# First attention of a six-layer block: the bias of the query, key and value projection and its dequantisation

## The diff under test

For batches 2 to 7 the bias is put into PSUM as well: the reciprocal of each token's step and the bias are both split into three bf16 pieces, laid out as 48 rows (6 pairs of pieces by 8 batches), and one more matmul per group of columns adds bias divided by step to the accumulation. What is left of the dequantisation, a multiplication by the step, is done by ScalarE in three activations: queries and keys (512 and 256 columns) one period earlier than VectorE did, and values (256 columns) at the start of the period. Batches 0 and 1 are dequantised on VectorE as before. VectorE makes the pieces at the start, ScalarE spreads the pieces of the step in six small activations, and the pieces of the bias go through DRAM. ScalarE's copies of the convolution's results now stand ahead of a normalisation instead of behind it.

```diff
+SUMMED = 2
+PIECES = 6
...
+        scale_pieces = sb("scale_pieces", [P, PIECES, B], BF16)
+        scale_rest = sb("scale_rest", [P, B])
+        bias_cols = sb("bias_cols", [P, 4 * C // P])
+        bias_rest = sb("bias_rest", [P, 4 * C // P])
+        bias_pieces = sb("bias_pieces", [P, 3, 4 * C // P], BF16)
+        bias_dram = nc.dram_tensor("bias_dram", (3, 4 * C), BF16)
+        scale_rows = XT[0:B * PIECES, :, :, :].rearrange("p a k t -> p (a k t)").bitcast(BF16).rearrange("p (b t) -> p b t", b=B)
+        bias_rows = scratch[0:B * PIECES, 6528:7040].bitcast(BF16)
+        assert NTAPS < 384
+        def dequantised(b, whole=True):
+
+            return b + 1 if b < SUMMED else 2 * b - SUMMED + 1 + whole
...
         @block.sync
             sp.dma_start(qkv_w, a["qkv_w"]).then_inc(qkv_in, 16)
+            sp.dma_start(bias_cols[:, :], a["qkv_bias"]).then_inc(w7_in, 16)
             sp.dma_start(qkv_b, rows("qkv_b", 3 * C)).then_inc(qkv_b_in, 16)
...
+            n = 4 * C // P
+            sp.wait_ge(w_made, 2)
+            sp.dma_start(bass.AP(bias_dram, 0, [[n, P], [4 * C, 3], [1, n]]), bias_pieces[:, :, :]).then_inc(w7_in, 16)
+            sp.wait_ge(w7_in, 32)
+            for lo, kinds in ((0, 3), (3, 2), (5, 1)):
+                sp.dma_start(bias_rows[lo * B:(lo + kinds) * B, :], bass.AP(bias_dram, 0, [[4 * C, kinds], [0, B], [1, 4 * C]]))\
+                    .then_inc(w7_in, 16)
             for h in range(2, HS):
                 toeplitz(h)
-            sp.wait_ge(S["A_deq"], B)
+            sp.wait_ge(S["A_deq"], dequantised(B - 1))
             sp.dma_start(gu_w[:, :, :], a["gu_w"]).then_inc(w2_in, 16)
-            sp.wait_ge(S["A_deq"], B)
+            sp.wait_ge(S["A_deq"], dequantised(B - 1))
...
         @block.vector
+            def split_bias():
+                dve.wait_ge(w7_in, 16)
+                dve.tensor_copy(bias_pieces[:, 0, :], bias_cols[:, :])
+                dve.drain()
+                dve.tensor_tensor(bias_rest[:, :], bias_cols[:, :], bias_pieces[:, 0, :], ALU.subtract)
+                dve.drain()
+                dve.tensor_copy(bias_pieces[:, 1, :], bias_rest[:, :])
+                dve.drain()
+                dve.tensor_tensor(bias_pieces[:, 2, :], bias_rest[:, :], bias_pieces[:, 1, :], ALU.subtract).then_inc(w_made, 1)
+
+            def split_scales():
+
+                dve.reciprocal(scale_rest[:, :], x_step[:, :])
+                dve.drain()
+                dve.tensor_copy(scale_pieces[:, 0:3, :], scale_rest[:, :].unsqueeze(1).broadcast_to([P, 3, B]))
+                dve.drain()
+                dve.tensor_tensor(scale_rest[:, :], scale_rest[:, :], scale_pieces[:, 0, :], ALU.subtract)
+                dve.drain()
+                dve.tensor_copy(scale_pieces[:, 3:5, :], scale_rest[:, :].unsqueeze(1).broadcast_to([P, 2, B]))
+                dve.drain()
+                dve.tensor_tensor(scale_pieces[:, 5, :], scale_rest[:, :], scale_pieces[:, 3, :], ALU.subtract).then_inc(S["A_x_by"], 1)
...
-            dve.tensor_reduce(wsc[:, 0:1], qkv_w, AX.XY, ALU.add, apply_absolute_value=True).then_inc(w_abs, 1)
+            dve.tensor_reduce(wsc[:, 0:1], qkv_w, AX.XY, ALU.add, apply_absolute_value=True).then_inc(w_made, 1)
+            split_bias()
             dve.wait_ge(w_abs_sum, 1)
             dve.tensor_scalar(wsc[:, 2:3], PS[:, 4, 0:1], 1.0 / (3 * C * C), TINY, ALU.mult, ALU.max)
             x_steps(slice(0, 2))
...
             def score_products(b):
...
                 if b:
                     dve.wait_ge(S["A_s"], b)
+                if b >= SUMMED:
+                    dve.wait_ge(S["A_deq"], dequantised(b, False))
...
             def value_products(b):
...
                 dve.wait_ge(S["A_exp"], b + 1)
+                if b >= SUMMED:
+                    dve.wait_ge(S["A_deq"], dequantised(b))
...
             for t in range(-1, B + 3):
                 if 0 <= t < B:
                     subtract_max(t)
+                if 0 <= t + 1 < SUMMED:
+                    dequantise(t + 1)
                 if 0 <= t + 1 < B:
-                    dequantise(t + 1)
                     score_products(t + 1)
                 if t == -1:
                     x_scales(1, slice(2, B))
                     x_steps(slice(2, B))
+                    split_scales()
                 if t == -1:
                     projection_abs()
...
         @block.scalar
             def copy_xqT(b):
                 act.wait_ge(S["A_xqT"], b + 1)
-                copy(xqT[:, b, :, :].rearrange("p k t -> p (k t)"), PS[:, 6, 0:P].bitcast(BF16))\
-                    .then_inc(S["A_xqT_sb"], 1)
+                last = copy(xqT[:, b, :, :].rearrange("p k t -> p (k t)"), PS[:, 6, 0:P].bitcast(BF16))
+                if b == SUMMED:
+                    for n in range(SUMMED, B):
+                        last = act.activation(scale_rows[:, n, :], PS[0:B * PIECES, 6, P:P + P // 2].bitcast(BF16), ACT.Copy,
+                                              scale=cst("batch_rows")[0:B * PIECES, n:n + 1])
+                last.then_inc(S["A_xqT_sb"], 1)
+
+            def dequantise_qk(b):
+                act.wait_ge(S["A_qkv"], 2 * b + 2)
+                act.wait_ge(S["A_qk"], 2 * b - 2)
+                act.activation(qkv_of(b)[:, 0:2 * C], qkv_ps[:, 0:2 * C], ACT.Copy, scale=x_step[:, b:b + 1])
+                act.activation(qkv_of(b)[:, 3 * C:4 * C], qkv_ps[:, 3 * C:4 * C], ACT.Copy, scale=x_step[:, b:b + 1])\
+                    .then_inc(S["A_deq"], 1)
+
+            def dequantise_v(b):
+                act.wait_ge(S["A_pv"], 2 * b - 2)
+                act.activation(qkv_of(b)[:, 2 * C:3 * C], qkv_ps[:, 2 * C:3 * C], ACT.Copy, scale=x_step[:, b:b + 1])\
+                    .then_inc(S["A_deq"], 1)
...
             for t in range(-1, B + 3):
+                if SUMMED <= t + 1 < B:
+                    dequantise_v(t + 1)
                 if 0 <= t < B:
                     exponentials(t)
                 if 0 <= t - 2 < B - 1:
                     squares(t - 1)
                 if 2 <= t + 3 < B:
                     copy_xqT(t + 3)
+                if SUMMED <= t + 2 < B:
+                    dequantise_qk(t + 2)
                 if t + 2 == B:
                     conv_copies((2 * t + 2, 2 * t + 3))
                 if t == B:
                     extend_q(0, 1)
+                if 0 <= t + 1 < B - 1:
+                    conv_copies((2 * t + 2, 2 * t + 3))
                 if 0 <= t - 3 < B - 2:
                     normalise((t - 3) // 2, (t - 3) % 2, 0, t - 2)
-                if 0 <= t + 1 < B - 1:
-                    conv_copies((2 * t + 2, 2 * t + 3))
...
         @block.tensor
             def transpose_xq(b):
...
+                if b == SUMMED:
+                    pe.wait_ge(S["A_x_by"], 3)
+                    last = pe.transpose(PS[0:B * PIECES, 6, P:P + P // 2].bitcast(BF16),
+                                        scale_pieces[:, :, :].rearrange("p n b -> p (n b)"), ident_bf[:, :])
                 last.then_inc(S["A_xqT"], 1)
 
             def qkv(b):
                 pe.wait_ge(S["A_xqT_sb"], b + 1)
                 if b:
-                    pe.wait_ge(S["A_deq"], b)
+                    pe.wait_ge(S["A_deq"], dequantised(b - 1))
                 for lo, w in ((0, qkv_sign[:, :, 0:512]), (512, qkv_sign[:, :, 512:768]), (768, k_sign)):
                     if b == 0 and lo == 768:
                         pe.wait_ge(w_signed, 2)
                     for k in range(KC):
                         last = pe.matmul(qkv_ps[:, lo:lo + w.shape[2]], xqT[:, b, k, :], w[:, k, :],
-                                         start=(k == 0), stop=(k == KC - 1))
+                                         start=(k == 0), stop=(k == KC - 1 and b < SUMMED))
+                    if b == SUMMED:
+                        pe.wait_ge(w7_in, 80)
+                    if b >= SUMMED:
+                        last = pe.matmul(qkv_ps[:, lo:lo + w.shape[2]], scale_rows[:, b, :], bias_rows[:, lo:lo + w.shape[2]],
+                                         start=False, stop=True)
                     if lo != 512:
                         last.then_inc(S["A_qkv"], 1)
...
```

More of the change, by code:

```diff
@@ L65 @@
 CONSTS = {"ident": 128, "ones": 128, "minus_half": 8, "ln_eps": 1, "minus_one": 1, "round": 1, "unround": 1, "rms_eps": 1,
-          "before": 128, "iota": 128, "causal": 64, "cos": 128, "sin": 128,
+          "batch_rows": 8, "before": 128, "iota": 128, "causal": 64, "cos": 128, "sin": 128,
           "edges": 8, "lower": 64, "first_slot": 8,
@@ L74 @@
 NCONST = _at
-FIRST_CONSTS = CONST_AT["before"][0]
+FIRST_CONSTS = CONST_AT["batch_rows"][0]
 def build(nc, a):
@@ L201, in build @@
         pads_clear = sem("pads_clear")
-        w_abs, w_abs_sum, w_signed = (sem(n) for n in ("w_abs", "w_abs_sum", "w_signed"))
+        w_made, w_abs_sum, w_signed = (sem(n) for n in ("w_made", "w_abs_sum", "w_signed"))
         x_in = [sem(f"x_in{n}") for n in range(2)]
@@ L650, in _ @@
                 gather_rows(i)
```

(11 more changed lines are left out.)

## The program it belongs to

```python
def _bitlinear(x, w, b):
    w_scale = jnp.maximum(jnp.mean(jnp.abs(w)), 1e-05)
    w_norm = w / w_scale
    w_q = jax.lax.stop_gradient(jnp.sign(w_norm) - w_norm) + w_norm
    x_scale = jnp.maximum(jnp.max(jnp.abs(x), axis=-1, keepdims=True), 1e-05)
    x_norm = x / x_scale * 127.0
    x_q = jax.lax.stop_gradient(jnp.round(x_norm) - x_norm) + x_norm
    return jnp.einsum('...i,oi->...o', x_q, w_q) * (x_scale * w_scale / 127.0) + b
...
qkv = _bitlinear(x, qkv_w, qkv_b).reshape(B, N, 3, H, D)
q, k, v = (qkv[:, :, 0], qkv[:, :, 1], qkv[:, :, 2])
...
    attn = jax.nn.softmax(jnp.einsum('blhd,blgd->blhg', qi, ki) * scale, axis=-1)
    local = jnp.einsum('blhg,blgd->blhd', attn, vi)
...
return _bitlinear(_rmsnorm(out, norm_w), proj_w, proj_b)
...
x = _layernorm(x + _L0_attn_ref(...), axis=-1)
x = _layernorm(x + _L0_xattn_ref(ctx_2048, ctx_2048, x, ...), axis=-1)
# then mixture of experts, attention, cross attention, routed feed-forward
```

## The kernel as it stood

| | |
|---|---|
| median (lowest to highest) | 651.05 us (650.55 to 651.96) |
| profiled execution, its own time | 650.55 us |
| span of the profiled execution | 648.7 us |
| busy over the span: PE, DVE, ACT, POOL | 566.1, 453.3, 252.1, 314.1 us |
| busy in 58 to 74 us: PE, DVE, ACT, POOL | 15.32, 15.42, 5.65, 9.62 of 16 us |
| busy in 106 to 122 us: PE, DVE, ACT, POOL | 13.59, 14.89, 4.32, 9.44 of 16 us |
| granted TensorE clock, from 10 to 138 us | 1.00 |
| VectorE's dequantisation, one pass of 512 columns | 0.74 us, 14 passes from 24 to 140 us |
| ScalarE's copy, 256 columns from PSUM | 0.37 us |
| bf16 projections of one batch on TensorE: 6 matmuls | about 0.7 us |

### Its profile

The page is one execution under the profiler, slowest core; times in us unless marked ns, Lnnn a source line. Parts: engine busy times, 40 slices in busy tenths (PEclk is TensorE's granted clock), DMA queues, the critical chain, the costliest instruction groups (busy, mean ns, idle before and its releaser), DMA issues.

```text
span 648.7 us, 11401 instructions
## 1 busy us (share of the span) xinstructions
PE 566.1 (87%) x4037; PEld 458.1 (71%) x4043; DVE 453.3 (70%) x980; ACT 252.1 (39%) x738; POOL 314.1 (48%) x387
## 2 busy tenths in 40 slices
PE   2899978874989899998789999999999899988782
PEld 1777767764988565655788898898898577766582
DVE  6999999999774722222776776776664478888946
ACT  3423333323233333332052542543443467676420
POOL 0335556677432177774467767766765121121201
PEclk9999999997889999998889999999999999999868
DMA  7300000243004134402100002400000000000001
GB/s 252 82 17 18 17 17 17 77 188 130 17 18 145 59 105 158 149 34 81 33 18 16 2 17 60 169 1 2 0 2 1 9 10 19 10 10 18 2 1 66
DMA packets 15320, 33.16 MB, mean 51 GB/s; under 512 B 2624, under 2 KB 11744, under 8 KB 14368
## 3 DMA queue, kind: packets, MB, share of 16 engines
q1 hardware_dynamic: 12912, 26.26, 12.3%
q0 software_dynamic: 2208, 6.03, 3.0%
q10 hardware_dynamic: 144, 0.14, 0.1%
HBM read 27.29 MB, written 5.14 MB: 50 GB/s over the span
## 4 chain that ended last, share of the span: by engine, by line
PE 42%; DVE 18%; issue 15%; POOL 10%; POOLq 8%; DVEq 4%; ACT 2%; DMA 1%; ACTq 0%
PE PS L2051 9%; PE PS L2009 6%; PE PS L1919 4%; PE PS L2025 4%; POOL WK L307 3%; POOLq L586 2%; PE PS L1769 2%; POOL shift L573 2%; POOLq L591 2%; PE PS L1940 2%; PE PS L2035 2%; PE PS L2044 1%; POOL back_dram L644 1%; PE PS L1938 1%; PE PS L2040 1%
## 5 line engine op out<-in xcount | busy, mean ns | idle before, releaser
L1383 ACT ACTIVATE WK<-PS 128x256 f32<-128x256 f32 (+4 forms) x158 | 64.9, 450 | 74.9 <-PE PS L2035 14.1
L1578 ACT ACTIVATE WK<-PS,nmx 128x64 f32<-128x64 f32 (+1 forms) x128 | 41.6, 350 | 65.2 <-DVE nmx L1219 65.2
L2009 PEld LDWEIGHTS PS<-XT,big 128*128 128x128 f32 x512 | 60.3, 193 | 8.7 <-DVE WK L1211 6.0
L2009 PE MATMUL PS<-XT,big 128*128 128x128 f32 x512 | 64.6, 280 | 1.6 <-DVE WK L1184 1.2
L2051 PE MATMUL PS<-big,WK 128*128 128x256 f32 x256 | 56.7, 379 | 0.7 <-ACT WK L1383 0.7
L2051 PEld LDWEIGHTS PS<-big,WK 128*128 128x128 f32 x256 | 48.0, 190 | 7.7 <-ACT WK L1383 1.5
L546 POOL TENSOR_TENSOR ve<-mv,const 128x1 f32<-128x1 f32 x16 | 3.1, 192 | 103.1 <-DVE mv L745 103.1
L691 POOL TENSOR_TENSOR WK<-WK 128x512 f32<-128x512 f32 x32 | 41.8, 1305 | 17.4 <-DVE WK L1211 17.4
L307 POOL TENSOR_TENSOR WK<-down 128x320 f32<-128x320 f32 x32 | 22.0, 722 | 56.4 <-DVE WK L813 56.4
L1211 DVE TENSOR_TENSOR WK<-PS,const 64x512 f32<-64x512 f32 x64 | 44.1, 689 | 0.9
L1726 PE MATMUL PS<-WK,const 128*128 128x256 f32 x192 | 42.6, 380 | 0.3 <-DVE WK L858 0.2
(11 more groups left out here) (316 smaller groups left out, 1391.4 us busy)
## 6 DMA issues: line engine op xcount, KB each, us to landing
gu_w<-in_gu_w SPq DMA_DIRECT2D x1, 3528.0 KB, 11.3
WK<-taps_dram SPq DMA_DIRECT2D x16, 128.0 KB, 2.9
WK<-in_expert_down_w SPq DMA_DIRECT2D x1, 2048.0 KB, 7.9
big<-in_wq SPq DMA_DIRECT2D x1, 2048.0 KB, 7.6
big<-in_wo SPq DMA_DIRECT2D x1, 2048.0 KB, 8.7
signs<-back_dram SPq DMA_DIRECT2D x8, 256.0 KB, 2.8
down<-in_ctxE SPq DMA_DIRECT2D x1, 1536.0 KB, 10.6
x_dram<-X SPq DMA_DIRECT2D x8, 128.0 KB, 1.7
```

Of the source, the lines that this page charges most:

```text
L1383: return act.activation(dst, src, ACT.Copy)
L1578: last = act.activation(weights(i)[:, n * w:(n + 1) * w], PS[:, k, n * w:(n + 1) * w], ACT.Exp, bias=nmx[:, b % 2, h:h + 1], scale=D1 ** - ...
L2009: last = pe.matmul(item_ps(2 + i)[:, n * T:(n + 1) * T], wq[:, k, c:c + D1], XT[:, b % 2, k, :], start=(k == 0), stop=(k == KC - 1))
```

## A guess before measuring

VectorE was taken to set the first attention's pace, with TensorE nearly as full, both at 15.7 us per period after the change. The terms -8.9 + 1.3 + 1.0 + 0.6 = -6.0 us gave 645.0 us, range 642.3 to 649.3 us.

## Measured

Change in run time: -1.1%.

The changed kernel takes 643.81 us in the median (641.96 to 644.63, four runs) against 650.8 us before: a ratio of 0.9891, interval 0.9865 to 0.9917. It is 6 to 7 us faster. The profiled span fell from 648.7 to 641.4 us.

What follows compares the result with a forecast made beforehand.

Steps and rivals of the forecast that it cites:

- The 8.9 us that the prediction took off VectorE: First attention: taking the 1.49 us dequantisation off VectorE in six batches saves 6 x 1.49 = 8.9 us.
- The pieces of the scales: After the first score products: five small dependent VectorE operations, about 0.26 us each with drain, add 1.3 us.
- The four operations on the bias: They fall into VectorE's wait for the weight sum and first projections and cost about nothing.
- TensorE's new work: First attention: three bf16 bias matmuls add about 0.4 us to 15.3 us of work per period, making 15.7 us.
- VectorE's waits: First attention: TensorE falls behind, and 1 us of new waits is allowed for VectorE.
- the slack ahead of the division: Value sums end some 3 to 6 us before the division needs them; this takes up most of TensorE's lag.
- Behind the stage: After the first attention: 0.6 us of the gain is lost, since VectorE waits for TensorE there anyway.
- The way to a slower kernel: First attention: TensorE bounds, its ScalarE wait left in: 17.6 us per period against 17.2, 654.8 us; chance of slower 0.08.

## Afterwards

### Why the prediction was right in time, and which of its terms were mis-sized

**The main cause.** VectorE set the pace of the first attention, and the change took two passes of 0.74 us each per batch off it for six batches. With only that part undone, the multiplication by the step back on VectorE and the bias still in the accumulation, the kernel took 651.35 us against 648.77 us for the kernel before on the same chip: none of the gain was left. By the profiles 2.2 us of its distance to the changed kernel arise only in the last 60 us, 1.1 us of them in a wait for TensorE at a lower granted clock (0.56 against 0.66); the rest is the stage's. Measured within the first attention, on VectorE's statistics of batch 5's residual, that kernel was 6.0 us behind the changed one, and 9.2 us behind a kernel in which TensorE has no bias matmuls and so doesn't hold VectorE up. The 8.9 us that the prediction took off VectorE for six batches are thus about what they were worth.

**The pieces of the scales: right in size.** Forecast was 1.3 us at the start for five small operations. They took 1.1 us; the next dequantisation starts 1.4 us later, for a gap of 0.48 us on VectorE now stands ahead of it, where before the change it came behind it. The four operations on the bias were forecast to fall into a wait, and did: the next value is there at 9.98 us instead of 9.96 us.

**TensorE's new work: the mis-sized step.** The prediction gave the three matmuls that add the bias 0.4 us per batch, by the durations of the six projections, and so 15.7 us for TensorE's period, just what VectorE needs. They took 1.06 us, and TensorE's period was 16.56 us with no wait in it. With the bias matmuls left out it was 15.50 us. Their columns are worth 0.43 us, as forecast: that is what they cost when they are padded with zeros from 48 to 128 rows. (The 0.7 us that the prediction took for six projections was short by the first of them, whose record is missing from the trace of the kernel before; with it they take 0.87 us, of which half the columns are 0.43 us.) The other 0.63 us come from changing between 128-row and 48-row matmuls six times per batch. Put side by side, with two changes, they cost 0.65 us. So TensorE became the bound of the stage. Where every matmul has 128 rows, a weight load starts while the matmul before it runs (0.22 us ahead of its own matmul); where the number of rows changes, it starts together with its own matmul. A change costs 0.105 us, about what one load takes, 93 to 98 ns. That an uncovered load is the whole of the price is read from these starts and was not tested. The Trainium skill, TensorEngine Tiling (Array Packing), section Key Properties, says that changing the tiling mode, and not just the tile, drains the engine. The trace would fit that, with 0.105 us for each change, but no run here shows that going from 128 to 48 rows is a change of mode. The Trainium skill, TensorE: Matmul & The Clock Gate, section LDWEIGHTS, says that a weight load takes the same time whatever its rows. The trace agrees nearly, with 93 ns for 48 rows and 98 ns for 128: what differs at a change is where the load stands, not how long it takes.

**VectorE's waits: mis-sized for that reason.** The prediction saw that TensorE would fall behind and that the slack ahead of the division would take up most of it, and allowed 1 us. The division waited 0.38 to 0.75 us in each of five periods, 3.1 us in total. With the three bias matmuls side by side the kernel took 640.99 us against 643.2 us for the changed one on the same chip, and with 128 rows its ratio to the kernel before was 0.9862 against 0.9902 and 0.9891; in both the waits were gone. A part of the 3.1 us, about 0.8 us, goes back to TensorE's clock between 20 and 32 us: with a granted clock of 0.80 and 0.91 there the waits were 3.0 us in total, and 2.2 us at 1.00 in a kernel that is the same up to there and differs later in the order of two steps on ScalarE. The kernels with the three side by side and with 128 rows had 1.00 in that stretch as well.

**Behind the stage: wrong in sign.** The prediction gave back 0.6 us behind the first attention, since VectorE waits for TensorE there anyway. On the statistics of the residuals the changed kernel is 5.1 us ahead at 160 us, 6.2 us from 163 to 179 us, 4.9 us from 185 to 197 us, 6.6 us at 302 us and 5.1 us at 346 us, then 5.7 to 5.8 us through the middle layers, and 6.7 us at VectorE's last operation. The microsecond that comes at 163 us is TensorE's clock in the gating of the second layer. In the kernel before:
```profile
162.00:164.00 2.00, 1.81 (x8) 1.81 (x9) 2.00 (x5) 0.00 (x0) 1.81 (x2) 0.50 0.00 0
164.00:166.00 2.00, 2.00 (x12) 2.00 (x11) 1.62 (x5) 0.00 (x0) 1.37 (x5) 0.50 0.00 0
166.00:168.00 2.00, 2.00 (x12) 2.00 (x12) 0.00 (x0) 0.00 (x0) 0.93 (x4) 0.54 0.00 0
```
and in the changed kernel:
```profile
158.00:160.00 2.00, 2.00 (x12) 2.00 (x11) 1.93 (x6) 0.00 (x0) 1.69 (x4) 0.50 0.00 0
160.00:162.00 2.00, 2.00 (x17) 2.00 (x17) 0.55 (x2) 0.00 (x0) 1.24 (x5) 0.88 0.00 0
```
Full speed is back sooner after the gating starts, and its first 32 matmuls take 5.46 us instead of 6.53 us. Both begin after a stretch in which TensorE had little to do (3.05 us of idle time right ahead of them in both). But this microsecond does not last. After the next idle time of about the same length in both, it is the changed kernel whose clock stays low for longer. Before the change:
```profile
184.48 5.02 PE L1769 MATMUL PS<-const,WK 128*128 128x128 f32 x28 [2.18 <-DVE WK L911]
```
and after it:
```profile
178.27 6.29 PE L1851 MATMUL PS<-const,WK 128*128 128x128 f32 x28 [2.19 <-DVE WK L962]
```
At a clock of 1.00 the next 28 such matmuls take 3.37 us in both. The granted clock was 0.87 and 0.71 before the change (182 to 186 and 186 to 190 us), and 0.50 and 0.70 after it (178 to 182 and 182 to 186 us). The last 0.6 us is the same sort of thing: VectorE's wait for TensorE near the end is 5.93 us instead of 6.54 us, at a granted clock of 0.66 instead of 0.60. Why the lower of the two levels, 1.2 GHz (0.50), ends earlier in one than in the other was not tried, and the swings between 200 and 370 us were not followed. So no run here shows that the change itself saves anything behind the stage: where the difference was followed, it is the clock that TensorE was granted.

**The sum.** Forecast was -8.9 + 1.3 + 1.0 + 0.6 = -6.0 us. Measured in the first attention: -8.9 for the passes, -0.5 for a small stall of VectorE (0.48 us, at 38.5 us) that is gone from there, +1.4 and +3.1, which makes -4.9 us where the traces show -5.1 us; and -1.6 us behind it, -6.7 us in all by VectorE's last operation. The profiled spans differ by 7.3 us, of which 0.6 us lie behind that operation and were not followed. The time came out close because waits sized 2 us too small met a tail that gave 1.6 us instead of taking 0.6 us: that the two cancel is luck.

**The way to a slower kernel: half of it came.** The prediction's way to a slower kernel was that TensorE becomes the bound with its wait for ScalarE's copy left in. TensorE did become the bound, but at 16.56 us per period and not at 17.6 us, since that wait (1.89 us before) did not stay. In the kernel before, ScalarE's normalisation stood ahead of the copies and was itself held up by GpSimd:
```profile
103.16 0.60 ACT L1393 ACTIVATE X<-R,shift,rstd 128x256 f32<-128x256 f32 x1 [2.48 <-POOL shift L573]
```
The copies began behind it, at 103.66 us. In the changed kernel ScalarE's new order matters little: with the normalisation ahead of the copies again the wait was 0.27 us and the period 16.65 us. There TensorE is ready for this step 8 to 9 us after the statistics of VectorE on which the normalisation depends, instead of 2.8 to 3.6 us, and so the normalisation has nothing left to wait for. The new order does take the wait away where TensorE comes early: with the step back on VectorE and the copies first TensorE was there 2.7 to 4.0 us after the statistics, and waited no more than 0.16 us.

### What to carry to other kernels

When work moves off the engine that sets the pace, add up the next busiest engine's period without its waits, and price what is added to it by its place and not by its columns: three short matmuls cost 1.06 us instead of 0.43 us because their rows differed from their neighbours'. Few rows save TensorE nothing here; pad them with zeros or set them side by side. Before a wait is added to a new period, look at what releases it, and whether it would still be there if the engine came later.

### What the runs showed of the hardware

A change between 128-row and 48-row bf16 matmuls on TensorE costs 0.105 to 0.11 us, by two arrangements of the same matmuls (six changes and two) against one with none. At a change the weight load starts together with its matmul; between matmuls of 128 rows it starts up to 0.22 us ahead. The granted clock can differ between runs of the same instructions: 0.80 and 1.00 in the stretch from 20 to 26 us, which was worth 0.8 us on TensorE and as much in VectorE's waits. It was low in both profiles of the changed kernel and at 1.00 in three of the five variants, among them the one that is the same up to there.
